# Stored weight sums in DRAM: 1 KB runs per partition in place of 7 KB

### Which function is being tuned?

```python
xn = layernorm(x)                                   # (4, 1024, 512)
# attention: rmsnorm, ternary weights, 16 heads of 32, decay by chunks of 128
qkv = rmsnorm(xn) @ weight_quant(qkv_w).T
...
o = scale * (intra + cross);  S = lam_T * S + kv     # scan over chunks
attn = rmsnorm(rmsnorm(o)) @ weight_quant(proj_w).T
# feed-forward, hidden size 2048
gate = xn @ w_gate.T
up = xn @ w_up.T
ffn = (silu(gate) * up) @ w_down.T
return x + attn + ffn
```

### What does the change do?

The DRAM tensor `made` gets another layout. Before, a tile's block was 128 partitions of 3,584 f16 elements (7,168 bytes in one run each). After, the block is seven slabs of 128 partitions by 512 f16 elements (1,024 bytes in one run each), and the store and the load go through a view of it with the partition first. The bytes, the layout in SBUF, the number of DMA instructions, their queues and their waits stay as they are.

```diff
-    made = nc.dram_tensor("made", (HT, P, both), F16).ap()
+    made = nc.dram_tensor("made", (HT, UNITS, P, 2 * UNIT), F16).ap().rearrange("h j p c -> h p j c")
...
-            e.dma_start(ring[h % RING], made[h % HT, :, :]).then_inc(ld_w[h % RING].sem, 16)
+            e.dma_start(ring[h % RING].rearrange("p (j c) -> p j c", j=UNITS), made[h % HT, :, :, :]).then_inc(ld_w[h % RING].sem, 16)
...
-                        e.dma_start(made[n, :, :], b_out[BUILD_SLOT[n]]).then_inc(st_b[BUILD_SLOT[n]], 16)
+                        e.dma_start(made[n, :, :, :], b_out[BUILD_SLOT[n]].rearrange("p (j c) -> p j c", j=UNITS)).then_inc(st_b[BUILD_SLOT[n]], 16)
```

### Where does the old version spend its time?

How to read it: one execution, slowest core, us unless ns; L and a number is a source line. 1 busy time by engine, 2 the same in 40 slices (tenths; PEclk the granted TensorE clock), 3 DMA queues, 4 the chain that set the end, 5 groups by cost and what they waited for, 6 DMA issues and landing times.

```text
span 1532.4 us, 26734 instructions
## 1 busy us (share of the span) xinstructions
PE 1339.8 (87%) x10060; PEld 903.7 (59%) x10060; DVE 1088.7 (71%) x2118; ACT 648.5 (42%) x1275; POOL 294.3 (19%) x296
## 2 busy tenths in 40 slices
PE   5899999988689988889987899888987889878899
PEld 3465545543376664666756676576755767557675
DVE  6989966977556786567865689476893658946576
ACT  7955424655233352334524335243442433424342
POOL 5400001455111211112111122011220112201111
PEclk9999999999889999999999999899998999989999
DMA  7232342477955349553594435944468543595342
GB/s 295 93 101 90 77 124 87 161 232 233 220 139 132 121 128 167 138 141 111 146 181 127 136 107 146 199 131 108 128 162 160 140 91 127 148 163 147 87 132 54
DMA packets 242558, 214.89 MB, mean 140 GB/s; under 512 B 147456, under 2 KB 212992, under 8 KB 240768
## 3 DMA queue, kind: packets, MB, share of 16 engines
q1 hardware_dynamic: 228320, 125.09, 35.2%
q10 hardware_dynamic: 14112, 88.10, 18.5%
HBM read 130.82 MB, written 23.07 MB: 100 GB/s over the span
## 4 chain that ended last, share of the span: by engine, by line
PE 55%; DVE 18%; issue 9%; DMA 8%; SPq 5%; ACT 3%; POOL 2%; ACTq 0%; DVEq 0%; POOLq 0%
PE bank L679 30%; PE bank L811 22%; DMA k_stack<-k_parts 4%; SPq L1234 3%; DVE stage L995 2%; DMA q_stack<-q_parts 2%; PE bank L721 2%; DVE arena L1109 2%; DVE wide L1661 1%; DMA wide<-up_t 1%; SPq L1335 1%; DVE sm_lo L995 1%; DVE xin L1132 1%; DVE sm L1037 1%; SPq L1236 1%
## 5 line engine op out<-in xcount | busy, mean ns | idle before, releaser
L811 PE MATMUL bank<-wide 128*128 128x256 f16 x4032 | 498.2, 281 | 38.3 <-issue 38.1
L811 PEld LDWEIGHTS bank<-wide 128*128 128x128 f16 x4032 | 402.8, 101 | 100.6 <-issue 40.9
L679 PE MATMUL bank<-wd_hi,arena 128*128 128x512 f16 x1024 | 326.3, 385 | 17.1 <-DVE arena L1109 14.5
L1204 POOL TENSOR_TENSOR wide<-wide 128x512 f32<-128x512 f32 x96 | 125.9, 1314 | 823.8 <-ACT wide L958 823.8
L679 PE MATMUL bank<-wd_lo,arena 128*128 128x512 f16 x512 | 197.1, 385 | 0.0
L679 PE MATMUL bank<-xt,wide 128*128 128x512 f16 x768 | 178.1, 387 | 6.7 <-ACT sg L972 3.3
L679 PEld LDWEIGHTS bank<-wd_hi,arena 128*128 128x128 f16 x1024 | 101.4, 99 | 138.3 <-DVE arena L1109 18.8
L1109 DVE SCALAR_TENSOR_TENSOR arena<-bank,small,arena 128x512 f32<-128x512 f32 x160 | 119.4, 746 | 41.3 <-PE bank L679 31.1
L1037 DVE TENSOR_TENSOR sm<-bank,mask 128x512 f32<-128x512 f32 x128 | 87.6, 684 | 71.9 <-PE bank L721 71.6
L679 PE MATMUL bank<-ht,wq 128*128 128x256 f16 x1024 | 127.6, 274 | 7.2 <-DVE arena L1109 3.5
L872 ACT ACTIVATE sm_hi<-sm 128x512 f16<-128x512 f32 x128 | 80.0, 625 | 127.0 <-DVE sm L1037 126.9
(11 more groups left out here) (215 smaller groups left out, 1928.4 us busy)
## 6 DMA issues: line engine op xcount, KB each, us to landing
wide<-made ACTq DMA_DIRECT2D x96, 896.0 KB, 5.6
made<-wide SPq DMA_DIRECT2D x16, 896.0 KB, 5.4
k_stack<-k_parts SPq DMA_DIRECT2D x192, 64.0 KB, 2.2
q_stack<-q_parts SPq DMA_DIRECT2D x192, 64.0 KB, 2.3
arena<-x SPq DMA_DIRECT2D x8, 1024.0 KB, 5.9
out<-arena SPq DMA_DIRECT2D x32, 256.0 KB, 10.4
xin<-x SPq DMA_DIRECT2D x30, 256.0 KB, 4.7
stage<-up_t SPq DMA_DIRECT2D x4, 1024.0 KB, 5.4
```

What stands on the lines that cost most here:

```text
L679: last = e.matmul(dst, a, b, start=start and n == 0, stop=stop and n == len(lhs) - 1)
L811: last = e.matmul(dst, tile_weights(h, n // 2, w, k), tile_x(n % 2, b, k), start=start and (k, n) == (0, 0), stop=(k, n) == (1, 2), skip_g ...
L1204: e.tensor_tensor(up[h % 2], up[h % 2], gt[h % 3], ALU.mult).then_inc(po["GT"].sem, 1)
```

### How fast was the old version?

| What | Value |
|---|---|
| Median of 3 runs | 1540.15 us |
| Profiled execution, its own time | 1534.2 us |
| Its span in the trace | 1532.4 us |
| Mean granted TensorE clock | 0.959 of full |
| TensorE matmul busy | 1339.8 us (87%) |
| VectorE busy | 1088.7 us (71%) |
| ScalarE busy | 648.5 us (42%) |
| GpSimd busy | 294.3 us (19%) |
| DMA queue of ScalarE (q10, nearly all of it the loads from `made`) | 14112 packets, 88.10 MB, 18.5% of the 16 DMA engines' span |
| DMA queue of SyncE (q1) | 228320 packets, 125.09 MB, 35.2% |

### Did it help?

Faster: a run takes 3.3% less time than it did.

The changed kernel takes 1494.74 us (median of 4 runs, 1482.08 to 1504.31) against 1541.0 us for the kernel before (median of 4). The ratio is 0.9673, with a 95% interval of 0.9611 to 0.9735: faster, by 46 us at the medians and by 50 us at the ratio. The profiled execution took 1495.15 us, its span is 1493.4 us, 39.0 us shorter than the 1532.4 us of before. The range given ahead (1508 to 1553 us) does not hold it.

A forecast was written before the change was run, and what follows sets the result against it. The prediction took TensorE as busy most of the time from block 2, with attention's small steps also handing on the path. From 1540 us, minus 13 gained on copy waits, plus 4 for issuing, it forecast 1531 us, range 1508 to 1553 us.

The forecast's parts named there:

- The mechanism: On the DMA engines, 7 KB load packets delay stack copies by 2 to 3.5 us; 1 KB runs cut that below 1 us.
- who is held up: Attention's stack copies, about 92 us of the chain of waits; a third to a half, 30 to 45 us, could go.
- The count for what other waits would take back: Other waits lie close behind the copies, TensorE being 87% busy, so only 13 us counted as gained.
- The price of issuing: On ScalarE's queue, 0.63 us instead of 0.33 us a load, 29 us over 96 loads; 4 us counted on the path.
- The slower side: More packets occupy DMA engines and queues longer, copies gain nothing, half the issue time reaches the path: 1555 us; slower, chance 0.24.

### Why was the prediction wrong?

**The main cause.** The change made the kernel 46 us faster at the medians (ratio 0.9673, interval 0.9611 to 0.9735), chiefly because the DMA transpose of the token sums at each block boundary, which the block's first seven-product matmuls wait for, is held up less by the two weight-sum loads beside it. It lands in 10.6 us where it took 17.0 us, at six boundaries, and TensorE's idle time ahead of those matmuls fell from 38.3 to 2.4 us, out of 39.0 us by which the profiled span got shorter. With 1 KB runs for just the two tiles loaded there, the kernel gained 36 us; with 7 KB runs kept and those two loads merely issued later at five of the six boundaries, it also gained 36 us.

**The mechanism was right in kind, for another DMA.** The forecast said that long packets of the loads stand in the way of copies on SyncE's queue, and that runs of 1 KB would shorten that. It holds for a transpose on that queue, which the forecast did not name. The hold of one packet fell from about 0.32 to 0.058 us. The Trainium skill, page "DMA: Bandwidth & Descriptors", section "Queues, rings and completion order", states that each DMA engine takes turns between the queues it has work for, a packet of several descriptors at a time. The transpose's landing times of 17.0, 14.4 and 10.6 us beside runs of 7, 3.5 and 1 KB agree in direction with turns that get longer with the runs; how many descriptors make a turn no run here shows.

**The step that failed: who is held up.** The forecast put the gain on the copies that stack q and k for the score products: of 92 us of the chain of waits, "30 to 45 us of the chain could go", and it counted 13 us of that. That wait did not move: the score products that wait for the copies stand idle for 82.1 us before and after, and a k copy over the span lands in 2.2 us before and 2.3 us after. The reading behind it came from one stretch of 60 us where k and q copies took 5.8 and 4.4 us beside five loads; in the matching stretch after the change they take 5.3 and 5.2 us beside five loads, though a load's packet holds an engine for 0.058 us only. It took "slow, and a load is running" for "slow because of the load's long packets". The wait that did go, 38.1 us in six pieces ahead of the seven-product matmuls, stood on the page of before but under "issue" (time for which the profile shows no releaser), with no DMA named, and the forecast passed over it.

**The count for what other waits would take back.** Of 30 to 45 us only 13 us were kept in the sum, because TensorE was 87% busy. But the wait that went was TensorE's own: 35.9 us of idle time left at the boundary, and its idle time in the whole span fell by 37.3 us. Little else ended just behind it there: with the wait gone, the matmuls follow the products before them with no gap, or one of 0.2 us, at five boundaries, and wait 2.0 us at the first. The wait had cost clock as well: the 90 matmuls behind it took 10.1 us at every boundary after, and 11.8 to 13.0 us at five of the six before, where the granted clock was 0.50 to 0.54 of full in their first 3.1 to 3.8 us. Other matmuls took longer instead, so TensorE's busy time fell by 1.7 us only.

**The price of issuing.** A load with one more dimension was put at 0.63 us, after the four-piece weight loads of SyncE's queue. It measured 0.367 us against 0.326 us, so 4 us of ScalarE's queue over the whole kernel and not 29 us. How much of it reached the path, where the forecast charged 4 us, no run here sets apart; with the extra pieces in just two tiles or in all 16 the kernel got faster.

**The slower side.** More packets did cost the DMA engines more, but little: the load queue's share rose from 18.5% to 20.2% of the span, and a load lands in 5.9 us against 5.6 us. The products that use the loads stand idle for 2.4 us in all. The forecast's slower way came to 1555 us, which its own range (up to 1553 us) did not hold.

**What stays open.** With 1 KB runs for the 14 tiles that are loaded elsewhere, the kernel gained 11 us (ratio 0.9926, interval 0.9893 to 0.9958) while the boundary wait stayed (46.4 us) and the score products' did too (81.8 us). Where these 11 us come from was not found: its profiled span is only 3.4 us shorter than that of before, and its timed runs had a mean granted clock of 0.956 against 0.951, which may be a cause or a consequence. Why the copies take 5.2 to 5.3 us beside loads even with 1 KB packets was not tested.

### What carries over to other kernels?

A bulk load that nobody waits for can still cost time through a small DMA on another queue that somebody does wait for. Look for it at block boundaries: count the waits of a group (six waits for six blocks), add the landing time to the issue of the DMA on the other queue, and see if it meets the start of the waiting instruction. Two cures served here, shorter runs for the bulk load or issuing it after the urgent DMA has landed; they cure one wait, and with both the kernel was not faster than with one (1500.25 us, against 1494.74 us with the shorter runs and 1506.18 us with the later loads).

### What did the runs show of the hardware?

- A DMA transpose of one half of the token sums lands in 6.1 us with no load beside it, in 10.6 us beside loads in 1 KB packets, 14.4 us beside 3.5 KB packets and 17.0 us beside 7 KB packets (medians of six in a trace).
- During a slow one (16.2 us) the engines were not saturated: their mean busy share fell to two to five tenths for a fifth of its time (8 of 40 slices in the middle), where it stayed at nine tenths or more beside 1 KB packets.
- A load's packet of 1,024 bytes cost about 0.056 us of an engine (20.2% of 16 engines' 1493.4 us over the loads' 86,016 packets), so seven cost 0.39 us, a little more than one of 7,168 bytes did (0.37 us, 18.5% of 16 engines' 1532.4 us over 12,288 packets). Both are upper estimates, as each share has the queue's other 1,824 packets in it.
- Seven times the runs cost ScalarE's queue 0.04 us more for each load to issue (0.367 against 0.326 us).
- After TensorE had stood idle for 5.10 to 9.21 us at a block boundary, its granted clock was 0.50 to 0.54 of full over the next 3.1 to 3.8 us, at five boundaries; after 2.89 us (before) and after 2.00 us (after the change) it was 1.00.
